# Cross-attention and mixture of experts: five key blocks projected ahead of the mask, and the mask read in whole rows

## What was changed

`SURE` goes from 4 to 5, so that five blocks are projected before the mask is known, with fewer weights waited for. The mask comes in pieces of whole rows (2, 2, 2, 1 and 1 tiles of 128 rows), counted between the steps of the query projection, one column of counts per piece, which VectorE adds up. The first four ring slots get their keys before the mask row is known, and the mask row by a transfer of its own. The loop over further blocks (`extra`, one pass at least) moves between blocks 3 and 4 of unit 0. The load of the whole context is cut into four and moved into units 2 to 5; the queries of the second half have a semaphore of their own.

```diff
-SURE = 4
+SURE = 5
+CTX_LOADS = 4
-    PIECES = [(t, min(8, NT - t)) for t in range(0, NT, 8)]
+    PIECES = [(0, 2), (2, 2), (4, 2), (6, 1), (7, 1)]
...
             for n, (t0, nt) in enumerate(PIECES):
-                cols = slice(t0 * KT, (t0 + nt) * KT)
-                sp.dma_start(mask_sb[:, :, cols], mask.rearrange("(t p) k -> p t k", p=P)[:, :, cols]) \
+                tiles = slice(t0, t0 + nt)
+                sp.dma_start(mask_sb[:, tiles, :], mask.rearrange("(t p) k -> p t k", p=P)[:, tiles, :]) \
                     .then_inc(mask_in[n], 16)
...
+            def sure_block(n):
+                for h in range(2):
+                    sp.dma_start(k_ring[h * HALF:h * HALF + MASK_ROW, n, :],
+                                 k_scr[h, 0:MASK_ROW, (NB - AHEAD + n) * BLK:(NB - AHEAD + n + 1) * BLK]) \
+                        .then_inc(k_in[n], 16)
...
+            sure_block(0)
             sp.wait_ge(q_stored, 16 * PARTS)
             load_queries(sp, 1, (0, 1), q_first)
             sp.wait_ge(dve_step, V_MROW)
+            for h in range(2):
+                r0 = h * HALF + MASK_ROW
+                sp.dma_start(k_ring[r0:r0 + 1, 0:AHEAD, :], mrow_bf[NT - 2 * AHEAD:NT, :]).then_inc(ring_mask, 16)
             sp.dma_start(k_scr[:, MASK_ROW, :].rearrange("h (t k) -> t h k", k=KT),
                          mrow_bf[:, :].unsqueeze(1).to_broadcast([NT, H, KT])).then_inc(mrow_stored, 16)
+            for n in range(1, AHEAD):
+                sure_block(n)
...
-            load_context(sp.snap(block_of(0, first)))
...
-            load_ahead(0, 32)
-            with sp.Fori(0, rest) as it:
-                blk = sp.snap(block_of(it, first))
+            load_context(NB - SURE - 1)
+            sp.wait_ge(mrow_stored, 16)
+            load_keys(slice(0, 1), slice(AHEAD, AHEAD + 1), slice((NB - SURE) * BLK, (NB - SURE + 1) * BLK), k_zero)
+            load_ahead(1, 64)
+            with sp.Fori(0, extra) as it:
+                blk = sp.snap(block_at(it + SURE))
...
-            sp.wait_ge(k_stored, rest * (16 * COPIES))
+            store_keys(sp, slice((NB - SURE) * BLK, TP), slice(0, SURE * BLK), 4, H, k_later)
+            sp.wait_ge(k_stored, extra * (16 * COPIES))
             sp.sem_inc(passed_sp, 1)
-            load_more(0)
-            store_keys(sp, sure_cols, slice(0, SURE * BLK), 4, H, k_later)
+            with sp.Fori(0, extra) as it:
...
+                load_keys(slice(0, 1), slot, bass.ds(blk * BLK, BLK), k_zero)
...
             sp.wait_ge(k_later, 16 * COPIES)
-            load_ahead(1, 64)
             load_max(0)
...
# ScalarE
-            act.wait_ge(small_in, 16 * N_SMALL)
+            std_dev(V_XN1 - 2)
+            act.wait_ge(kv_weights, 48)
             act.wait_ge(k_mm, 1)
...
-            std_dev(V_XN1 - 2)
...
-            act.dma_start(ctx_all[:, :], ctxT).then_inc(ctx_in, 16)
...
+                if 2 <= u < 2 + CTX_LOADS:
+                    cols = slice((u - 2) * TP // CTX_LOADS, (u - 1) * TP // CTX_LOADS)
+                    act.dma_start(ctx_all[:, cols], ctxT[:, cols]).then_inc(ctx_in, 16)
...
# TensorE
+            count_mask(0)
             pe.wait_ge(dve_step, V_XN1)
             for c in range(QC):
-                transpose_tiles(tmp_b, c, 2 + c)
+                transpose_tiles(tmp_b, c, 3 + c)
+            count_mask(1)
...
-            for n, (t0, nt) in enumerate(PIECES):
-                pe.wait_ge(mask_in[n], 16)
-                for t in range(t0, t0 + nt):
-                    for j in range(QT):
-                        last = nc.tensor.matmul(PS[:, 2, t:t + 1], mask_f8[:, j, t * KT:(t + 1) * KT],
-                                                ones_8[:, :], start=j == 0, stop=j == QT - 1)
+            for n in range(2, len(PIECES)):
+                last = count_mask(n)
...
                     if s == 0:
-                        with pe.Fori(0, nblk) as it:
+                        for it in range(AHEAD):
                             attention_block(base, it, None, None, m, None, None, masked)
+                        project_extra()
+                        with pe.Fori(1, rest) as it:
+                            attention_block(base, it + LAG, None, None, m, None, None, masked)
                         continue
```

More of the change, by code:

```diff
@@ L78, in xattn_moe @@
     NI = len(ICH)
-    PIECES = [(t, min(8, NT - t)) for t in range(0, NT, 8)]
+    PIECES = [(0, 2), (2, 2), (4, 2), (6, 1), (7, 1)]
     assert D == P and QC == 2 and QT == 8 and H == 16 and NI == 3 and E % 2 == 0 and NB % 2 == 0
-    assert MIN_BLK <= NB and SURE == AHEAD < MIN_BLK and NB + LAG + 1 < RING and NB + AHEAD <= RING
+    assert SURE == MIN_BLK < NB and AHEAD < MIN_BLK and NB + LAG + 1 < RING and NB + AHEAD <= RING
     k_scr = nc.dram_tensor("k_scr", (H, MAX_ROW, TP), BF16, kind="Internal").ap()
@@ L152, in xattn_moe @@
         flag = sb("flag", [P, 3, NT])
+        counts = sb("counts", [P, NT])
         row = sb("row", [1, 4, 2 * NB])
-        ctl = sb("ctl", [1, 5], I32)
+        ctl = sb("ctl", [1, 7], I32)
         slope = sb("slope", [1, 4])
@@ L193, in xattn_moe @@
         q_rest = sem("q_rest")
+        q_late = sem("q_late")
         q_rows_in = sem("q_rows_in")
@@ L208, in xattn_moe @@
         k_more = sem("k_more")
+        k_zero = sem("k_zero")
+        ring_mask = sem("ring_mask")
         passed_sp = sem("passed_sp")
@@ L240, in xattn_moe @@
         N_CONST = 13
-        N_SMALL = 8
+        N_SMALL = 5
         OB = 6
@@ L257, in xattn_moe @@
         V_RES = V_QPARTS + 3
-        V_FLAG = V_RES + 3
+        V_FLAG = V_RES + 4
         V_MROW = V_FLAG + 1
-        V_CTL = V_MROW + 5
+        V_CTL = V_MROW + 7
         V_NORM_A = V_CTL + 8
@@ L269, in xattn_moe, with block_at @@
         A_QPART = 5
-        def block_of(it, first):
-            return nc.s_assert_within(it + first, 0, NB - SURE, skip_runtime_bounds_check_because="it <= NB - SURE - first")
+        k_sure = PS[:, 0:3, :].rearrange("p b k -> p (b k)")[:, 0:SURE * BLK]
+        def block_at(at):
+            return nc.s_assert_within(at * -1 + (NB - 1), 0, NB - SURE,
+                                      skip_runtime_bounds_check_because="positions from AHEAD on are blocks from NB - 1 down")
         def store_part(sp, j, cols, own, h0, h1, landed):
@@ L314, in _ @@
                     .then_inc(q_stored, 16)
+            k_src = k_scr.rearrange("(p h) r k -> h r p k", h=2)
+            def sure_block(n):
[3 more added lines that the diff above has]
+                        .then_inc(k_in[n], 16)
+            sp.sem_inc(k_more, 32)
+            for n in range(AHEAD):
+                sp.sem_inc(k_in[n], 32)
+            sp.wait_ge(consts, N_CONST)
+            sp.wait_ge(ring_set, 1)
+            sp.wait_ge(k_first, 16 * COPIES)
+            sure_block(0)
             sp.wait_ge(q_stored, 16 * PARTS)
@@ L337, in load_block @@
                 sp.sem_inc(passed_sp, 1)
-                for h in range(2):
-                    sp.dma_start(k_ring[h * HALF:h * HALF + MAX_ROW, slot, :],
-                                 k_src[h, :, bass.ds(p, 1), bass.ds(blk * BLK, BLK)]).then_inc(landed, 16)
+                load_keys(bass.ds(p, 1), slot, bass.ds(blk * BLK, BLK), landed)
             def load_ahead(unit, seen):
                 for n in range(AHEAD):
-                    load_block(unit, n, NB - SURE + n, k_in[n], seen)
+                    load_block(unit, n, NB - AHEAD + n, k_in[n], seen)
             def load_more(s):
+                before = sp.snap(s - 1)
                 with sp.Fori(0, rest) as it:
-                    load_block(s, it + AHEAD, sp.snap(block_of(it, first)), k_more, (rest * s + it) * 32 + 32)
+                    load_block(s, it + AHEAD, sp.snap(block_at(it + AHEAD)), k_more, (rest * before + it) * 32 + 32)
             def load_max(unit):
@@ L381, in _ @@
                 sp.sem_inc(passed_sp, 1)
-                load_context(sp.snap(block_of(it + 1, first)))
-            sp.wait_ge(k_stored, rest * (16 * COPIES))
+                load_context(sp.snap(nc.s_assert_within((it * -1 + (2 * NB - SURE - 2)) % NB, 0, NB - 1)))
+            store_keys(sp, slice((NB - SURE) * BLK, TP), slice(0, SURE * BLK), 4, H, k_later)
+            sp.wait_ge(k_stored, extra * (16 * COPIES))
             sp.sem_inc(passed_sp, 1)
-            load_more(0)
-            store_keys(sp, sure_cols, slice(0, SURE * BLK), 4, H, k_later)
-            sp.wait_ge(blk_in, rest * 16 + 16)
+            with sp.Fori(0, extra) as it:
+                slot = bass.ds(sp.snap(nc.s_assert_within(it + SURE + aside, SURE, NB - 1,
+                                                          skip_runtime_bounds_check_because="aside is 0 past MIN_BLK")), 1)
+                blk = sp.snap(block_at(it + SURE))
+                sp.wait_ge(k_zero, it * 32 + 32)
+                sp.sem_inc(passed_sp, 1)
+                load_keys(slice(0, 1), slot, bass.ds(blk * BLK, BLK), k_zero)
+            sp.wait_ge(k_zero, extra * 32 + 32)
```

(148 more changed lines are left out.)

75 lines of the change are left out of this document (35 added, 40 removed).

## The program it belongs to

```python
def xattn(query, key, value, mask, Wq, bq, Wk, bk, Wv, bv, Wo, bo):
    q = einsum('bsd,hwd->bhsw', query, Wq) + bq[:, None, :]
    k = einsum('btd,hwd->bhtw', key, Wk) + bk[:, None, :]
    v = einsum('btd,hwd->bhtw', value, Wv) + bv[:, None, :]
    logits = where(mask, -1e8, einsum('bhsw,bhtw->bhst', q, k))
    attn = einsum('bhst,bhtw->bhsw', softmax(logits), v) / sqrt(8)
    return einsum('bhsw,ohw->bso', attn, Wo) + bo
x = x + xattn(layernorm(x), ctx, ctx, mask, ...)   # x 1024x128, ctx 6404x128, mask 1024x6404
x = x + moe(layernorm(x))                          # shared expert + top 2 of 7, hidden 352
```

## The kernel as it stood

| what | value |
|---|---|
| median of 3 executions | 474.51 us (473.5 to 475.95) |
| the profiled execution's own time | 472.47 us |
| its span in the profile | 470.8 us |
| mean granted TensorE clock | 0.882 |
| PE busy | 377.6 us (80%) |
| DVE busy | 329.6 us (70%) |
| ACT busy | 231.2 us (49%) |
| chain that ended last, largest shares | PE 63%, DVE 16%, issue 6%, DMA 5% |

### Its profile

How to read it: one execution, slowest core, us unless ns; L and a number is a source line. 1 busy time by engine, 2 the same in 40 slices (tenths; PEclk the granted TensorE clock), 3 DMA queues, 4 the chain that set the end, 5 groups by cost and what they waited for, 6 DMA issues and landing times.

```text
span 470.8 us, 12994 instructions
## 1 busy us (share of the span) xinstructions
PE 377.6 (80%) x3467; PEld 197.9 (42%) x3467; DVE 329.6 (70%) x494; ACT 231.2 (49%) x406; POOL 117.9 (25%) x388
## 2 busy tenths in 40 slices
PE   0684410599999999999999998894449999999996
PEld 0563200122332323232222232221437888988885
DVE  7252433789999999999998999716478556564743
ACT  0310100278888888888878888572113233233321
POOL 6001100244444554445454445220000000000000
PEclk9965555589999999999999999798557999999999
DMA  7991595000000000000000000210000030111101
GB/s 210 292 303 39 129 279 198 27 8 24 23 24 19 15 18 24 24 24 19 17 17 20 25 23 22 52 45 2 0 0 2 5 89 0 46 46 46 46 0 45
DMA packets 30473, 26.43 MB, mean 56 GB/s; under 512 B 4365, under 2 KB 27957, under 8 KB 30293
## 3 DMA queue, kind: packets, MB, share of 16 engines
q1 hardware_dynamic: 27297, 20.38, 15.0%
q10 hardware_dynamic: 2964, 5.27, 4.0%
q0 software_dynamic: 160, 0.13, 0.2%
HBM read 22.05 MB, written 3.49 MB: 54 GB/s over the span
## 4 chain that ended last, share of the span: by engine, by line
PE 63%; DVE 16%; issue 6%; DMA 5%; SPq 3%; ACT 2%; POOL 2%; DVEq 1%; ACTq 1%; POOLq 1%
PE PS L929 15%; PE PS L801 12%; PE PS L786 11%; PE PS L940 9%; PE PS L769 8%; DVE tile_max L1067 7%; DMA k_scr<-k_parts 3%; PE PS L732 2%; DMA rb_sb<-in_rb 2%; SPq L278 2%; POOL k_max L524 2%; DVE maxT L1080 1%; PE PS L700 1%; DVE unit_max L1075 1%; ACT mask_sb L655 1%
## 5 line engine op out<-in xcount | busy, mean ns | idle before, releaser
L1067 DVE TENSOR_REDUCE tile_max<-PS 128x1024 f32 x160 | 189.0, 1213 | 34.5 <-PE PS L769 32.3
L655 ACT ACTIVATE mask_sb<-PS 128x512 f32<-128x512 f32 x320 | 179.1, 595 | 46.0 <-PE PS L786 42.0
L786 PE MATMUL PS<-q_st,k_exp 52*128 52x512 bf16 x320 | 108.5, 391 | 3.9 <-ACT mask_sb L655 2.1
L769 PE MATMUL PS<-k_max,q_st 52*128 52x256 bf16 x640 | 80.1, 289 | 36.1 <-POOL k_max L524 26.7
L801 PE MATMUL PS<-mask_sb,v_now 128*9 128x256 f32 x1280 | 101.3, 389 | 2.3 <-DVE tile_max L1067 1.6
L929 PE MATMUL PS<-xn_parts,w_parts 128*128 128x512 f32 (+1 forms) x288 | 71.8, 406 | 1.1 <-DVE w_parts L1173 1.1
L786 PEld LDWEIGHTS PS<-q_st,k_exp 52*128 52x128 bf16 x320 | 29.0, 93 | 82.3 <-ACT mask_sb L655 62.9
L685 ACT ACTIVATE k_parts<-PS 128x512 f32<-128x512 f32 (+1 forms) x48 | 28.7, 598 | 70.2 <-PE PS L929 70.2
L929 PEld LDWEIGHTS PS<-xn_parts,w_parts 128*128 128x128 f32 (+1 forms) x288 | 52.3, 185 | 15.5 <-issue 1.2
L769 PEld LDWEIGHTS PS<-k_max,q_st 52*128 52x128 bf16 x640 | 26.3, 96 | 66.0 <-issue 32.6
L1223 DVE TENSOR_TENSOR q_st<-k_parts,PS 128x512 f32<-128x512 f32 (+1 forms) x48 | 32.5, 685 | 26.9 <-ACT k_parts L685 26.9
(11 more groups left out here) (137 smaller groups left out, 213.9 us busy)
## 6 DMA issues: line engine op xcount, KB each, us to landing
mask_sb<-in_mask SPq DMA_DIRECT2D x6, 1024.0 KB, 15.1
k_ring<-k_scr SPq DMA_DIRECT2D x168, 24.5 KB
ctx_all<-in_ctxT ACTq DMA_DIRECT2D x1, 3328.0 KB, 16.4
k_parts<-in_gu SPq DMA_DIRECT2D x8, 352.0 KB, 3.0
k_scr<-k_parts SPq DMA_DIRECT2D x6, 192.0 KB
k_parts<-in_dn SPq DMA_DIRECT2D x8, 128.0 KB, 2.8
k_scr<-k_parts SPq DMA_DIRECT2D x12, 64.0 KB, 4.8
q_scr<-ctx_all SPq DMA_DIRECT2D x3, 256.0 KB, 3.5
```

The source lines that it names most:

```text
L655: nc.scalar.activation(prob[:, b, h, :], PS[:, h, :], ACT.Exp).then_inc(exp_done, 1)
L769: last = nc.tensor.matmul(scores, q_st[rows, m, q0:q0 + P], k_max[rows, :], start=True, stop=not masked)
L786: last = nc.tensor.matmul(PS[:, h, :], k_exp[rows, b * KT:(b + 1) * KT], q_st[rows, e, :], start=True, stop=not masked)
L1067: nc.vector.tensor_reduce(tile_max[:, s % 2, :, bass.ds(it, 1)].rearrange("p (h i t) a -> p h i (t a)", h=2, i=2) [:, :, i, :], PS[:, SM + ...
```

## Timing with the edit

The kernel now needs 2.6% less time.

The changed kernel takes 460.38 us (median of 4, 456.78 to 463.16) against 474.0 us of the kernel before (median of 4): ratio 0.9742, 95% interval [0.9699, 0.9786]. The medians lie 13.6 us apart; by the interval the gain is 10 to 14 us.

A forecast was written before the change was run, and what follows sets the result against it. The prediction took the chain of waits at the program's head as the bound: unit 0's maxima at the queries at about 76.5 us, against exp scores at 90.17, loop unchanged at 14 us per unit; 13.5 us less, 461 us, range 454 to 468.

The forecast's parts named there:

- Fifth block: Head, unit 0: fifth block projected early, idle pass between blocks 3 and 4; unit 0 ends at about 61 us.
- Context load: Stores of remaining keys: out at about 61 to 66 us, without the 3,328 KB load beside them 7 us, landing at 73.
- Control values: Head, mask counting: counting mask tiles while the others arrive brings the control values from 45 to about 40 us.
- First maxima: Head, unit 0: mask row written straight into the ring brings the first maxima from 54.4 to about 46 us.
- The sum: Whole kernel: unit 0's maxima reach the queries at about 76.5 us; 13.5 us less, 461 us.
- The loop behind: Attention loop behind the head: keeps its 14 us per unit.
- The reason given for a slower end: Mask load: whole rows arriving late, a last piece 15 us later shifting all behind it, about 476 us; slower: chance 0.04.

## Review

### Why the prediction was right, and where not

The kernel went from 474.0 to 460.4 us, where 461 us was forecast. The main cause is that the exponentials of the first unit start 12.2 us earlier (the first scores they are taken of, called first exp scores here, at 77.95 instead of 90.17 us) and everything behind them starts with them. In eight profiles those scores came between 73.98 and 90.17 us, and what followed took 380.3 to 383.6 us in all of them. Three waits ahead of that point are shorter, and lengthening any one of them again costs time: with the fifth block held until the loop over further blocks (one idle pass here, whose result nobody uses) has stored and loaded its own, 468.7 us; with the 3.3 MB context load again beside the stores of the keys, 468.9 us; with the control values late again, 467.1 us (the mask in columns was part of that run, alone it took 461.3 us). These add up to 22.7 us, more than the 13.6 us won. So they are no shares of a sum: each run lengthens a chain that was built for all three. Before, some of these waits ran side by side: the fifth block's load into the ring went out by 65.5 us and landed by 76.0, with the context load and the stores of other keys on the way. The ring slots filled before the mask row is known, and that row's own transfer, were not put back alone.

- **Fifth block.** The prediction said that unit 0 would end when its fifth block needn't be projected behind the mask, at about 61 us instead of 79.7. Its maxima were reduced to one (its fold) at 62.9 us. With that block alone held back this came at 77.55 us, and unit 1's maxima followed only then. Right, though the old delay was put down to projecting, storing and loading the block, and the forecast had no term for the 10.5 us that this load then took beside the context load.
- **Context load.** The remaining stores were forecast to go out at 61 to 66 us and to land 7 us after that, without the context load beside them. They went out at 65.0 to 70.1 us, and the load queued behind them, of the idle pass's own block, landed at 74.7; only then did unit 0's maxima go out, ready since 65.7. With the context load put back the store that the chain waited for held it for 14.28 us. Right in kind; the start 4 us late.
- **Control values.** Forecast at 40 us, by counting mask tiles while the others arrive; they came at 38.4 us. This step failed in its cause: with the mask in columns and counted in one stretch they still came at 39.2 us, and the kernel took 461.3 us. What made them early is that the first projection waits for three small transfers instead of eight (weights and biases), or that ScalarE takes the layer norm's root first, or both: with both undone as well they came at 44.0 us. Which of the two it is, and whether the mask's new order would make up for their loss, was not tried.
- **First maxima.** Forecast 6 us behind the control values, by writing the mask row straight into the ring, they came 11.0 us behind, farther than the 9.4 us before the change. This is the term that was mis-sized: the loads of the other queries, 672 KB, which the change moved ahead to the same moment and the forecast put at nothing, hold back the first ring slots. With them held until the first scores were done, the distance was 8.2 us; what makes up the rest is open.
- **The sum.** The rows of the maxima were forecast to reach the queries at 76.5 us and came at 77.9. Of the 3.4 us by which the first maxima were late, unit 0's maxima (13.9 us instead of 15) and the transfers behind them (14.6 us instead of 15.5) made good 2. That the time came within 0.6 us of the forecast is partly luck: of the 5 us by which the distance to the first maxima was mis-sized, control values 1.6 us early for another reason and these 2 us took back all but 1.4, and single executions spread over 6 us.
- **The loop behind.** Forecast to keep its 14 us per unit. From unit 1 on the folds follow each other at 14.00 us on average before and 14.15 us after; in the other runs named here at 14.08 to 14.13 us, with the context load inside these units or not. Why is not shown. From first exp scores to last fold the profiled execution of the changed kernel took 207.5 us, that of before 204.8. In the other runs named here it took 206 to 207 us. That is most of the reason why the profiled span shrank by only 9.3 us; the gain in time, by its interval, is 10 to 14 us.

The reason given for a slower end, a mask that arrives late in whole rows, was wrong in sign: rows came at 423 GB/s, columns at 352 in the same two microseconds. TensorE gave part of that back, since it did the query product at a granted clock of 0.50 (1.2 GHz) behind the first counts (3.76 us instead of 1.95 at 1.00); its last counts ended at 34.1 us instead of 35.6, and the control values came 0.8 us earlier.

### What to carry to other kernels

When a pipeline's start hangs on one queue that issues transfers in order, look at what each transfer there waits for, and keep large loads that nobody needs yet away from it, whichever engine issues them. When several parts of a change aim at the same point, put each back alone: here the mask's new order was worth nothing that could be measured in the kernel's time, and a shorter wait for weights and an earlier step of ScalarE, undone together, carried what was credited to it. Look also at what a change moves ahead without meaning to: the loads of the other queries landed beside the first ring slots.

### What the hardware showed beyond that

The same load of one block into the ring (two transfers of 24.5 KB) held the chain for 1.70 us with the stores ahead of it already landed, 3.16 us right behind six stores of 240 KB, and 3.92 us behind them in the run with the context load, which itself had landed by then (issued at 59.5 us, 15.4 us to landing). Before the change, with the context load under way and six stores issued right behind, it took about 10.5 us. Runs whose head was not changed gave control values between 36.9 and 38.4 us, so a shift of a microsecond there, seen in one profile, says little.
